# Two side tables instead of four for the scatter-add of a graph layer

**Profile.** One profiled execution on the slowest core, in us unless ns is written; L12 is line 12 of the kernel. 1 busy time (PEld: TensorE's weight loads), 2 busy tenths in 40 slices (PEclk: granted clock), 3 DMA queues, 4 the chain that ended last, 5 costly groups with the idle time before them and its releaser, 6 DMA issues. The chain is left out here.

```text
span 16070.0 us, 270453 instructions
## 1 busy us (share of the span) xinstructions
PE 10128.9 (63%) x50536; PEld 8292.2 (52%) x50537; DVE 9671.9 (60%) x33658; ACT 4430.3 (28%) x11280; POOL 9242.2 (58%) x8713
## 2 busy tenths in 40 slices
PE   0356666557877777524444444469999999914666
PEld 0155555423356666524444444447777777713555
DVE  2267677525555555555555555458777877785557
ACT  0211111112300000011111111136666666613443
POOL 2077777500057777638888888727777777711113
PEclk9588898758965555556666666689999999958998
DMA  7144444302333333235555555546555556525664
GB/s 251 56 124 128 128 129 128 96 8 113 141 93 78 78 78 78 73 72 70 70 69 70 69 69 70 89 135 146 145 146 145 145 145 146 145 68 143 150 150 114
DMA packets 2082787, 1747.73 MB, mean 109 GB/s; under 512 B 654151, under 2 KB 1808424, under 8 KB 2068394
## 3 DMA queue, kind: packets, MB, share of 16 engines
q0 software_dynamic: 485696, 722.14, 23.0%
q1 hardware_dynamic: 1535562, 927.79, 20.9%
q10 hardware_dynamic: 61408, 96.48, 1.8%
HBM read 1281.70 MB, written 525.27 MB: 112 GB/s over the span
## 5 line engine op out<-in xcount | busy, mean ns | idle before, releaser
L1275 POOL DMA_INDIRECT scratch_side<-e_sums,e_index x1760 | 2779.5, 1579 | 549.1 <-issue 482.7
L1038 POOL DMA_INDIRECT e_msg<-scratch_hw,e_gidx x1760 | 1687.2, 959 | 1985.8 <-ACT e_gidx L1076 1449.7
L543 POOL DMA_INDIRECT e_kv<-scratch_kv,e_gidx x1760 | 1729.8, 983 | 1000.8 <-issue 513.6
L1290 PE MATMUL e_ps_j<-e_same,e_collect 128*128 128x128 f32 x3520 | 900.0, 436 | 1948.4 <-DVE e_same L1341 1948.4
L1770 POOL DMA_INDIRECT e_skv<-scratch_skv,e_gidx x1760 | 1752.8, 996 | 649.9 <-issue 542.3
L1290 PEld LDWEIGHTS e_ps_j<-e_same,e_collect 128*128 128x128 f32 x3520 | 771.0, 323 | 2068.4 <-DVE e_same L1341 1829.9
L1807 PE MATMUL e_ps_h<-l_kvq,e_spread 128*128 x3520 | 1507.8, 509 | 110.4 <-issue 60.8
L1066 PE MATMUL e_ps_a<-e_msg,e_collect 128*128 128x128 f32 x3520 | 904.7, 439 | 653.4 <-issue 407.6
L577 PE MATMUL e_ps_a<-e_vals,e_collect 128*128 128x152 f32 x3520 | 672.2, 342 | 883.4 <-DVE e_vals L664 880.3
L1066 PEld LDWEIGHTS e_ps_a<-e_msg,e_collect 128*128 128x128 f32 x3520 | 783.8, 328 | 692.2 <-issue 430.7
L577 PEld LDWEIGHTS e_ps_a<-e_vals,e_collect 128*128 128x128 f32 x3520 | 558.8, 219 | 996.0 <-issue 559.6
(11 more groups left out here) (335 smaller groups left out, 23408.5 us busy)
## 6 DMA issues: line engine op xcount, KB each, us to landing
e_dlr<-scratch_dlrow SPq DMA_DIRECT2D x880, 128.0 KB, 2.9
e_srow<-scratch_srcrow SPq DMA_DIRECT2D x440, 256.0 KB, 3.4
scratch_v<-e_vo SPq DMA_DIRECT2D x440, 256.0 KB
s_vin<-scratch_v SPq DMA_DIRECT2D x440, 256.0 KB, 2.8
scratch_hw<-m_hw SPq DMA_DIRECT2D x98, 1024.0 KB
e_attr<-scratch_attr SPq DMA_DIRECT2D x1760, 34.0 KB
scratch_attr<-in_attr ACTq DMA_DIRECT2D x1, 56576.0 KB, 193.3
e_dlr<-scratch_dlrow SPq DMA_DIRECT2D x220, 256.0 KB, 3.3
```

Of the source, the lines that this page charges most:

```text
L543: pool.indirect_dma_start(out=kv[:, b % KB, u, :], out_offset=None, in_=dram.kv, in_offset=bass.IndirectOffsetOnAxis(ap=gidx[:, b // KB, b ...
L1038: pool.indirect_dma_start(out=msg[:, b % KB, u, :], out_offset=None, in_=dram.hw, in_offset=bass.IndirectOffsetOnAxis(ap=gidx[:, b // KB, ...
L1275: pool.indirect_dma_start(out=dram.side[u], out_offset=bass.IndirectOffsetOnAxis(ap=index[:, b % KB, u:u + 1], axis=0), in_=sums[:, b % KB ...
L1290: t = pe.matmul(ps_j[:, b % 2, u, :], collect[:, b % 2, u, :], same[:, b % 2, u, :], start=True, stop=True)
```

**Timings so far.**

| | us |
|---|---|
| time, median of 3 runs | 16052.72 |
| lowest and highest | 16050.25, 16055.8 |
| the profiled execution's own time | 16071.83 |
| its span | 16070.0 |
| adding DMAs of the third edge layer, first and last start | 7046.4, 10359.7 |
| POOL busy with them | 2779.5 |
| whole program: PE, DVE, POOL, ACT busy | 10128.9, 9671.9, 9242.2, 4430.3 |

**Task.**

```python
def _L2_gnn_ref(x, edge_index, dist_weight, W0, W1):
    row, col = edge_index[0], edge_index[1]
    deg = jax.ops.segment_sum(jnp.ones_like(dist_weight), col, num_segments=n)
    deg_inv_sqrt = jnp.where(deg > 0, jax.lax.rsqrt(deg), 0.0)
    w = dist_weight * deg_inv_sqrt[row] * deg_inv_sqrt[col]
    side_embed = jax.ops.segment_sum(w[:, None] * x[col], row, num_segments=n)
    bi_embed = x * side_embed
    return side_embed @ W0.T + bi_embed @ W1.T
```

**Change tried.** The number of tables becomes a constant of its own, ST = 2. Slot u of a group adds into table u % 2, so an add now waits for the landing of the add two before it. Half as many DMAs clear the tables, and the mixing stage loads two tables and adds them with one addition.

```diff
+ST = 2
...
-        added = [st.gather_sem(f"added{u}") for u in range(GS)]
+        added = [st.gather_sem(f"added{t}") for t in range(ST)]
...
-                pool.wait_ge(dram.cleared, 16 * 9 * GS)
+                pool.wait_ge(dram.cleared, 16 * 9 * ST)
...
                     for u in range(GS):
-                        if has(TG, i, b, -1):
-
-                            hold(pool, added[u], 16 * (UT * i + b))
+                        if u >= ST or has(TG, i, b, -1):
+
+                            hold(pool, added[u % ST], 16 * (GS // ST * (UT * i + b) + u // ST))
                         pool.indirect_dma_start(
-                            out=dram.side[u], out_offset=bass.IndirectOffsetOnAxis(ap=index[:, b % KB, u:u + 1], axis=0),
-                            in_=sums[:, b % KB, u, :], in_offset=None, compute_op=ALU.add).then_inc(added[u], 16)
+                            out=dram.side[u % ST], out_offset=bass.IndirectOffsetOnAxis(ap=index[:, b % KB, u:u + 1], axis=0),
+                            in_=sums[:, b % KB, u, :], in_offset=None, compute_op=ALU.add).then_inc(added[u % ST], 16)
...
                     if has(TG, i, b, -KB):
-                        for u in range(GS):
-
-                            act.wait_ge(added[u], 16 * (UT * i + b - KB + 1))
+                        for t in range(ST):
+
+                            act.wait_ge(added[t], 16 * GS // ST * (UT * i + b - KB + 1))
...
-                    for u in range(GS):
-                        sp.dma_start(tab[:, j % 2, u], pair(dram.side[u], j)).then_inc(tab_in[j % 2], 16)
+                    for t in range(ST):
+                        sp.dma_start(tab[:, j % 2, t], pair(dram.side[t], j)).then_inc(tab_in[j % 2], 16)
...
-                    arrived(pool, tab_in, j, GS)
+                    arrived(pool, tab_in, j, ST)
                     a = tab[:, j % 2]
-                    nc.gpsimd.tensor_tensor(a[:, 0:2], a[:, 0:2], a[:, 2:4], ALU.add).then_inc(part_ready, 1)
-                    after(pool, part_ready, j)
                     after(pool, side_ready, j, 2)
                     nc.gpsimd.tensor_tensor(tsum[:, j % 2], a[:, 0], a[:, 1], ALU.add).then_inc(tsum_ready, 1)
...
-        dram.side = [scratch(f"side{u}", [NP + P, D]) for u in range(GS)]
+        dram.side = [scratch(f"side{t}", [NP + P, D]) for t in range(ST)]
```

More of the change, by code:

```diff
@@ L1271, in group @@
                     for u in range(GS):
-                        if has(TG, i, b, -1):
-                            hold(pool, added[u], 16 * (UT * i + b))
+                        if u >= ST or has(TG, i, b, -1):
+                            hold(pool, added[u % ST], 16 * (GS // ST * (UT * i + b) + u // ST))
                         pool.indirect_dma_start(
-                            out=dram.side[u], out_offset=bass.IndirectOffsetOnAxis(ap=index[:, b % KB, u:u + 1], axis=0),
-                            in_=sums[:, b % KB, u, :], in_offset=None, compute_op=ALU.add).then_inc(added[u], 16)
+                            out=dram.side[u % ST], out_offset=bass.IndirectOffsetOnAxis(ap=index[:, b % KB, u:u + 1], axis=0),
+                            in_=sums[:, b % KB, u, :], in_offset=None, compute_op=ALU.add).then_inc(added[u % ST], 16)
                 turns(pool, TG, group)
-                for u in range(GS):
-                    pool.wait_ge(added[u], 16 * TG)
+                for t in range(ST):
+                    pool.wait_ge(added[t], 16 * GS // ST * TG)
             @block.tensor
@@ L1355, in group @@
                     if has(TG, i, b, -KB):
-                        for u in range(GS):
-                            hold(dve, added[u], 16 * (g - KB + 1))
+                        for t in range(ST):
+                            hold(dve, added[t], 16 * GS // ST * (g - KB + 1))
                     ch.link(nc.vector.tensor_copy(index[:, b % KB, :], dest[:]))
@@ L1382, in mix_2 @@
         cols, mean = st.sb("cols", [P, 2]), st.sb("mean", [P, 6])
-        tab, h2 = st.sb("tab", [P, 2, GS, 2, D]), st.sb("h2", [P, 3, 2, D])
+        tab, h2 = st.sb("tab", [P, 2, ST, 2, D]), st.sb("h2", [P, 3, 2, D])
         tsum, side = st.sb("tsum", [P, 2, 2, D]), st.sb("side", [P, 2, 2, D])
@@ L1398, in mix_2 @@
         x_in = [st.sem(f"x_in{k}") for k in range(4)]
-        part_ready, tsum_ready, side_ready, bi_ready = st.sem("part_ready"), st.sem("tsum_ready"), st.sem("side_ready"), st.sem("bi_ready")
+        tsum_ready, side_ready, bi_ready = st.sem("tsum_ready"), st.sem("side_ready"), st.sem("bi_ready")
         side_turned, sT_ready, mixed, xt_ready = st.sem("side_turned"), st.sem("sT_ready"), st.sem("mixed"), st.sem("xt_ready")
```

**Estimate beforehand.** POOL was taken to bound the third edge layer, its adds unchanged. 16052.7 + 18 (late landings) - 20 (clears) - 2 (mixing stage) = 16049 us; predicted 16050 us, range 16015 to 16150 us.

**After the run.** The edit cost 2.6% of the run time.

With two side tables the kernel takes 16463.49 us (median of 4 runs, 16459.74 to 16471.35) against 16053.88 us before: a ratio of 1.0256, 95% interval 1.0238 to 1.0274, so 410 us more. The profiled execution's span is 16469.5 us, 399.5 us more than the one of before. POOL is busy for less time in all (9220.4 against 9242.2 us), and PE, DVE and ACT are within 12 us of before: no engine has more work, and nearly all of the added time is waiting.

What follows compares the result with a forecast made beforehand.

Steps and rivals of the forecast that it cites:

- Landing and hiding: Third edge layer: landing 3.3 plus gap 0.3 is 3.6 us, under 3.77 us for two adds, so the median add stays hidden.
- The tail: Third edge layer: landings up to 5.6 us are not hidden behind POOL, put at 0.01 us per add, 1760 adds, +18 us.
- strongest way to slower: Third edge layer: semaphore seen 0.25 us later, 3.85 us per two adds, +70 and +50, less 22: about 16150 us; slower 0.35.
- the same tail: Third edge layer: late landings' cost if the semaphore is seen 0.25 us later, put at +50 us.
- The clears: First projection: half of the 36 clears dropped, returning half of the 42.1 us of waits for DMA, -20 us.
- The mixing stage: Mixing stage: one POOL add of 1.27 us per pair dropped, but POOL idles there; only the first pair's head shortens, -2 us.

**Why the prediction was wrong.**

The forecast was no change (16050 us, 16015 to 16150); the kernel took 16463.5 us against 16053.9, 410 us more.

**The main cause.** With two tables each adding DMA waits for the landing of the one issued two before it, and the way from an add's start over its landing to the start of the add that waits is longer than the two adds of POOL's work that should hide it (3.77 us). It was shown without touching the tables: with four tables and only the wait moved from the fourth add before to the second, the third edge layer went from 3319 to 3849 us and the kernel from 16119.2 to 16650.5 us. At a distance of three the layer took 3322 us.

**Landing and hiding.** The prediction read the median landing, 3.3 us, off the profile, and that stayed 3.3 us in every run. The first step that failed is the next one, "landing 3.3 plus a gap of 0.3 is 3.6 us", less than the 3.77 us of two adds. The 0.3 us is the gap before an add whose wait was long over. With each add waiting for the one directly before it, the spacing is the round trip itself: 4.088 us on average, and the start comes 0.73 us behind the landing at the median; 3.3 + 0.73 is already more than 3.77. In the kernel with two tables VectorE runs 3.36 us after the start of an add that it waits for, and POOL's dependent add 4.00 us after it. What POOL does in between was not told apart; in particular, the no-op between the wait and the DMA was not taken out. This floor costs 880 x (4.088 - 3.773) = 277 us, where two adds of the unchanged layer take 3.773 us on the same chip.

**The tail.** The second step that failed is the price of late landings, 18 us in all, 0.01 us per add, put between the median and the largest landing time. They are no rare tail: in the kernel before, a quarter of all adds, those of slot 2 (the third of the four slots 0 to 3 of a group), land 4.13 us after their start at the median, the others 3.3. On the chip of these experiments 530 - 277 = 253 us of the loss are above the floor. VectorE starts a burst of some 3 us whenever the last add of a group has landed, so it always meets the adds of slots 1 and 2, and an add beside its TENSOR_TENSORs lands late. In the kernel with two tables, on the chip of the result, the adds that waited started 4.37 and 4.51 us after those of slots 1 and 2, and 4.07 and 4.21 us after those of slots 0 and 3; from landing to start it was 0.73 us wherever the wait was open. An estimate from that kernel's own times: if each add starts 0.305 us after the end of the one before it, or 0.73 us after the landing of the one two before it, whichever is later, the layer comes to 3739 us (measured 3771), and to 3558 us if the 403 adds that landed later than 3.45 us had landed after 3.25. So late landings are worth about 180 of the 458 us. When four other VectorE instructions, the masks, were taken out of its loop, so that its two TENSOR_TENSORs fell on slot 1 in most groups, that slot's landing rose to 4.55 us, its round trip to 5.26 us and the layer by 268 us. That VectorE's phase moves the layer by this much is shown; that all 253 us come from it is not. Before the change the same bursts met the same adds, and nothing waited for these adds soon enough to feel it. The prediction's strongest way to slower had the right place, with 0.25 us more behind the landing and 16150 us as the end; it had 0.55 us behind the landing where 0.73 us was measured, its 50 us for "the same tail" is not the 18 us of the forecast and still too little, and at some 96 us it was sized at less than a quarter of what came.

Most of that delay lies ahead of the transfers: in the kernel before, with the 512-byte packets given to the adds in order of time, the middle one of an add's 128 starts 3.13 us after the start of an add of slot 2 and 2.53 us after the others. The Trainium skill, "SBUF — State Buffer", in "SBUF: two separate sides", says that VectorE and GpSimd share one pair of ports under an exclusive lock, and that a DMA issued by GpSimd waits for its descriptors while VectorE runs an instruction in a 2-port mode; an instruction with two SBUF inputs takes the lock only against a GpSimd instruction that reads SBUF. The traces agree that VectorE can hold up such a DMA, and here instructions with two SBUF inputs did it: in the kernel without the masks, with both of them beside an add of slot 1, POOL's 1.56 us rose to 1.99 us at the median and the landing from 3.32 to 4.55 us. The masks did not: 63 adds of the kernel before had them alone beside them and landed after 3.30 us. That the lock is the reason is not shown by any run.

**The clears.** Their return was put at 20 us, half of the waits for DMA in the first projection (42.1 us, the waits of two engines added up). Those waits did fall by 21.4 us. But 6.9 us of it came back as waiting for PE, ACT's idle time ahead of its copy fell by 10.3 us, and the first add started 10.8 us sooner: what the two engines save side by side does not add up.

**The mixing stage.** It was put at 2 us, since POOL was idle there and PE busy: an addition in POOL's idle time was taken to cost no other engine anything, and that step failed. The stage gave back 43.7 us; alone, on another chip, 50 us of the kernel's time. The dropped POOL addition of 1.27 us was not on the path by its own time, but VectorE's normalisations took 898 ns on average with it and 522 ns without, and a step of the stage went from 7.74 to 6.97 us on average; 48 x 0.77 = 37 us is most of the 43.7. Within the kernel before, a normalisation with no POOL addition beside it took 340 ns and one beside the dropped addition 1031 ns. The Trainium skill's same section bears on this too: by it the engine that takes the shared ports first holds them for a whole instruction and the other waits. Here VectorE's next instruction started 0.01 us after the end of POOL's addition, at the median of 49.

The sum as it came out: +458 (edge layer) - 11 (clears) - 44 (mixing stage) = +403 us, against 399.5 us between the two spans of the profiled executions.

**What to carry to other kernels.**

A buffer or table may be dropped when the round trip of what waits for it fits between two uses with room to spare, and that round trip has to be measured with the wait open: a gap of 0.3 us seen between instructions that waited for nothing hid 0.73 us behind the landing here. Read the landings by slot and not by their median alone: one slot in four landed 0.8 us later than the rest. When the margin is a few per cent of the period, look at which other engine's burst is locked to the same event; it will meet the same slot every time, so it is no noise to be averaged. An idle engine's instruction can still be worth its removal, if a busy engine runs slower beside it.

**What the runs showed of the hardware.**

- POOL starts an indirect adding DMA 0.73 us after the landing that it waits for (with each add waiting for the one before it, 0.730 to 0.731 us for the middle 80% of 1759 adds), VectorE's index cast 0.09 us after it.
- An adding DMA that POOL issues beside a VectorE TENSOR_TENSOR of 128x512 f32 lands late: in the kernel before 4.13 us after its start instead of 3.30, while POOL's own 1.56 us often show nothing of it (1.58 at the median).
- Two VectorE TENSOR_TENSORs of 128x512 f32 beside POOL's work for an indirect DMA raise it from 1.56 to 1.99 us, its landing from 3.32 to 4.55 us, and the time to the start of what waits for the DMA from 4.1 to 5.26 us. So 0.4 us shows as busy, and the rest lies between that and the landing.
- A VectorE TENSOR_SCALAR of 128x128 f32 takes 340 ns alone, 745 ns beside a POOL TENSOR_TENSOR of 128x256 f32 and 1031 ns beside one of 128x512.
- Taking four VectorE instructions (1.1 us per group) out of a loop whose VectorE was idle for half of the time made the layer 268 us slower, by moving the others.
- With a wait for the add two before, the edge layer took 3771 us on one chip and 3849 and 3851 us on two others, while the untouched layer took 3313 us on the first and 3319 on the second (it was not profiled on the third): a loop that waits for its landings differs more from chip to chip than the rest of the kernel.
